# Second-layer attention: values products grouped two key tiles at a time, and the projection jobs moved around scores and transposes

**Profile.** One profiled execution on the slowest core, in us unless ns is written; L12 is line 12 of the kernel. 1 busy time (PEld: TensorE's weight loads), 2 busy tenths in 40 slices (PEclk: granted clock), 3 DMA queues, 4 the chain that ended last, 5 costly groups with the idle time before them and its releaser, 6 DMA issues.

```text
span 1221.4 us, 20006 instructions
## 1 busy us (share of the span) xinstructions
PE 1134.9 (93%) x7168; PEld 564.6 (46%) x7168; DVE 846.3 (69%) x1828; ACT 792.5 (65%) x1772; POOL 104.8 (9%) x171
## 2 busy tenths in 40 slices
PE   4799999998798899999999999999999999998975
PEld 2334343444354354544544564434454456554633
DVE  4888989856553477766666777866657676896753
ACT  3277767776645676777577757776757775776530
POOL 6110110112121000000000000000000000000000
PEclk9999999999988999999999999999999999999998
DMA  3412130213200000000000000000000000000000
GB/s 100 98 40 55 56 100 22 75 35 87 75 17 2 1 2 1 1 1 1 1 1 1 2 1 1 1 1 10 1 1 1 1 1 1 1 2 1 10 0 18
DMA packets 17481, 25.10 MB, mean 21 GB/s; under 512 B 5352, under 2 KB 9448, under 8 KB 17000
## 3 DMA queue, kind: packets, MB, share of 16 engines
q1 hardware_dynamic: 15912, 22.00, 7.0%
q0 software_dynamic: 1472, 1.82, 0.5%
HBM read 7.72 MB, written 1.05 MB: 7 GB/s over the span
## 4 chain that ended last, share of the span: by engine, by line
PE 80%; DVE 9%; ACT 5%; issue 3%; POOL 1%; DMA 1%; SPq 1%; DVEq 0%; ACTq 0%; POOLq 0%
PE ps_a L951 14%; PE ps_o L995 10%; PE ps_g L748 8%; PE ps_b L965 8%; PE ps_o L929 6%; PE ps_o L999 4%; PE ps_g L870 3%; PE ps_b L891 3%; PE ps_a L908 3%; PE ps_g L758 3%; PE ps_g L781 3%; PE ps_g L848 3%; PE ps_b L974 2%; DVE neg L1331 2%; PE ps_a L891 2%
## 5 line engine op out<-in xcount | busy, mean ns | idle before, releaser
L1107 ACT ACTIVATE p_t<-ps_b 128x512 f32<-128x512 f32 x320 | 177.6, 598 | 158.8 <-PE ps_b L965 106.9
L1062 ACT ACTIVATE p_t<-ps_a 128x512 f32<-128x512 f32 (+1 forms) x384 | 207.6, 593 | 103.2 <-PE ps_a L908 100.4
L1342 DVE TENSOR_REDUCE neg_max<-ps_a 128x2 f32<-128x1024 f32 (+1 forms) x192 | 207.1, 1079 | 54.5 <-PE ps_a L951 52.4
L951 PE MATMUL ps_a<-k,q 64*128 64x512 f32 (+1 forms) x1024 | 196.8, 480 | 2.6 <-ACT p L1086 2.6
L1086 ACT ACTIVATE p<-ps_a,neg_max 128x512 f32<-128x512 f32 x256 | 173.8, 690 | 6.8 <-DVE neg_max L1342 6.7
L995 PE MATMUL ps_o<-p_t,v 128*64 128x512 f32 x512 | 138.1, 618 | 0.0
L965 PEld LDWEIGHTS ps_b<-ident_r,p_r 128*128 128x128 f32 x1024 | 94.8, 141 | 93.5 <-issue 61.6
L951 PEld LDWEIGHTS ps_a<-k,q 64*128 64x128 f32 x1024 | 75.9, 186 | 119.0 <-issue 101.6
L748 PE MATMUL ps_g<-h_t,w 128*128 128x512 f32 x216 | 122.5, 649 | 4.6 <-DVE q_parts L1285 2.8
L1331 DVE TENSOR_REDUCE neg<-ps_b 128x1 f32<-128x512 f32 x171 | 112.2, 684 | 10.3 <-PE ps_b L891 9.5
L1353 DVE TENSOR_SCALAR p<-p,r_sum 128x512 f32<-128x512 f32 x256 | 116.1, 496 | 4.6
(11 more groups left out here) (125 smaller groups left out, 1445.2 us busy)
## 6 DMA issues: line engine op xcount, KB each, us to landing
q<-q_parts SPq DMA_DIRECT2D x128, 64.0 KB, 2.1
k<-k_parts SPq DMA_DIRECT2D x64, 64.0 KB, 2.0
w<-wimg_dram SPq DMA_DIRECT2D x2, 1024.0 KB, 5.3
k<-k_parts SPq DMA_DIRECT2D x64, 19.2 KB, 1.8
w<-wimg_dram SPq DMA_DIRECT2D x1, 1088.0 KB, 5.5
xs<-x_dram POOLq DMA_DIRECT2D x4, 256.0 KB, 4.2
out_dram<-xs SPq DMA_DIRECT2D x4, 256.0 KB, 2.2
w<-wimg_dram SPq DMA_DIRECT2D x1, 960.0 KB, 5.3
```

What stands on the lines that cost most here:

```text
L951: last = pe.matmul(ps_a[:, 2 * (n % 2) + e, nk * pp:nk * pp + nk], q1[64 * e:64 * e + 64, par, pp, 128 * i:128 * i + 128], k1[64 * e:64 * ...
L1062: act.activation(p_t[0:kn, m % NPT, 2 * pp + e, :], ps_a[0:kn, n % 3, :], ACT.Exp).then_inc(exp0_done[e], 1)
L1107: act.activation(p_t[:, 2 * par + half, :, cols], ps_b[:, half, :].rearrange("k (n q) -> k n q", n=4), ACT.Copy).then_inc(pt_copied, 1)
L1342: dve.tensor_reduce(neg_max[:, n % NR, :, 0:np_], ps_a[:, banks, 0:np_ * nk].rearrange("q e (p k) -> q e p k", p=np_), AX.X, ALU.max, nega ...
```

**Timings so far.**

| | before |
|---|---|
| median of 3 runs | 1231.19 us (1229.87 to 1234.25) |
| profiled execution, its own time | 1223.19 us |
| its span | 1221.4 us |
| TensorE (PE) busy | 1134.9 us, 93% |
| TensorE weight loads (PEld) busy | 564.6 us, 46% |
| VectorE (DVE) busy | 846.3 us, 69% |
| ScalarE (ACT) busy | 792.5 us, 65% |
| GpSimd (POOL) busy | 104.8 us, 9% |
| chain that ended last | PE 80%, DVE 9%, ACT 5%, issue 3% |

**Computes.**

```python
def _attn(xq, xc, Wq, Wk, Wv, Wo, bo):
    B, N, _ = xq.shape
    S = xc.shape[1]
    q = (xq @ Wq).reshape(B, N, HEADS, D_HEAD)
    k = (xc @ Wk).reshape(B, S, HEADS, D_HEAD)
    v = (xc @ Wv).reshape(B, S, HEADS, D_HEAD)
    scale = D_HEAD ** (-0.5)
    scores = jnp.einsum('bnhd,bshd->bhns', q, k) * scale
    attn = jax.nn.softmax(scores, axis=-1)
    out = jnp.einsum('bhns,bshd->bnhd', attn, v).reshape(B, N, HEADS * D_HEAD)
    return out @ Wo + bo
...
x = _attn(_ln(x, g1, b1), _ln(x, g1, b1), Wq1, Wk1, Wv1, Wo1, bo1) + x
x = _attn(_ln(x, g2, b2), context, Wq2, Wk2, Wv2, Wo2, bo2) + x
x = _geglu_ff(_ln(x, g3, b3), Wp, bp, Wf, bf) + x
```

**Change tried.** For the slots of the second layer, TensorE's order in a slot becomes: in every second slot the values products of two tiles of keys, one behind the other (none in the slots between); then the scores; the job at the even place; the transposes; the job at the odd place. The values of a unit start one slot later, and the copy of their result keeps its slot. In the first layer's slots the order stays. ScalarE takes out the even job ahead of copying the transposed probabilities, and no longer behind. A run of slots is delayed in steps of two, so that it starts at an even distance from the first.

```diff
 def values_from(r, s):
-    return START[r] + QT * (s + 1) + LAG_C
+    return START[r] + QT * (s + 1) + LAG_C + 1
...
-        delays[late] += 1
+        delays[late] += 2
...
 def copy_at(g):
 
     for r in range(FIRST_1, len(RUNS)):
-        u, rest = divmod(g - values_from(r, 1), QT)
-        if rest == 0 and 0 <= u < units(r) and (is_own(r) or u == units(r) - 1):
+        u, rest = divmod(g - values_from(r, 0), QT)
+        if rest == QT - 1 and 0 <= u < units(r) and (is_own(r) or u == units(r) - 1):
             return r, u
     return None
...
                 if exponents_at(g):
                     exponent_scores(*exponents_at(g))
-                if slot_at(g):
-                    scores(*slot_at(g))
-                if slot_at(g - LAG_T):
-                    r, _, _, n = slot_at(g - LAG_T)
-                    prob_transposes(r, n)
-                for job in jobs_at(2 * g):
-                    product(job)
+                if g < START[FIRST_1]:
+                    for job in jobs_at(2 * g):
+                        product(job)
                 for r, g4, kt, half in values0_at(g):
                     values0(r, g4, kt, half)
-                if values_at(g):
-                    values(*values_at(g))
+                if g >= START[FIRST_1]:
+                    if (g - START[FIRST_1]) % 2 == 0:
+                        for slot in (g, g + 1):
+                            if values_at(slot):
+                                values(*values_at(slot))
+                    if slot_at(g):
+                        scores(*slot_at(g))
+                    for job in jobs_at(2 * g):
+                        product(job)
+                    if slot_at(g - LAG_T):
+                        r, _, _, n = slot_at(g - LAG_T)
+                        prob_transposes(r, n)
                 for job in jobs_at(2 * g + 1):
                     product(job)
...
                 if slot_at(g - LAG_E):
                     exps(*slot_at(g - LAG_E))
+                evict(2 * g)
                 if slot_at(g - LAG_C):
                     copy_transposed(*slot_at(g - LAG_C))
-                evict(2 * g)
```

**Forecast.** TensorE was taken to bound the second layer, so only costs between its groups could change: 10 us from grouping plus 6 from odd jobs less 4 for the shared bank, 12 us saved, giving 1219 us, range 1208 to 1233.

**Effect.** Slower: a run takes 1.1% more time than it did.

| | before | after |
|---|---|---|
| median | 1229.3 us of 10 runs (1222.7 to 1234.5) | 1244.76 us of 10 runs (1236.0 to 1251.1) |
| ratio | | 1.0108, 95% interval 1.0075 to 1.0141 |
| profiled execution, its span | 1223.19 us, 1221.4 us | 1244.56 us, 1242.7 us |
| TensorE busy | 1134.9 us | 1138.2 us |
| VectorE, ScalarE busy | 846.3, 792.5 us | 847.6, 776.4 us |

What follows compares the result with a forecast made beforehand.

Steps and rivals of the forecast that it cites:

- TensorE bounds the second layer: From 600 to 700 us TensorE is busy all 100 us at full clock; only what it pays between its groups can change.
- Each change of tiling costs about 0.16 us, and grouping saves one in two slots (10 us): In self-attention, two slots have five changes of tiling instead of six; 64 pairs at 0.16 us save 10 us.
- Odd jobs save another 6 us, as they stand behind full-width transposes: In self-attention, about 40 odd jobs each save one change of tiling of 0.16 us, having stood behind a values product.
- The shared bank costs 4 us (0.2 us on 20 slots): Odd jobs come only the transposes' 0.71 us after the even job's end, not a 1.01 us values product; 4 us lost.
- Cross-attention gains nothing: In cross-attention the values product is full-width already, so grouping was to save 0 us there.
- The strongest way to slower: Values bursts and ScalarE's order delay scores, 0.2 us over 192 slots: 38 us less 16 gained, 1253 us; slower 0.12.

**Why the prediction was wrong.**

The forecast was 1219 us, as 10 us saved by grouping, 6 us saved around odd jobs and 4 us lost to the shared bank. Measured were 1244.8 us against 1229.3, 1.1% slower.

The main cause: a slot has up to two jobs, the even and the odd, and all share one PSUM bank. In the old order a values product stood between the two, and it covered the time in which the even job's result leaves the bank. The change took it away and left only the transposes there. With the jobs moved and the values single between transposes and odd job the kernel took 1231.1 us, as before; with the same jobs and the single values at the start of the slot 1249.6 us. That one move costs 18.6 us, and the grouping itself gives 4.9 us of it back.

- **TensorE bounds the second layer.** Right, but it left out that TensorE was only full because that product hid the shared bank. TensorE's busy time went from 1134.9 to 1138.2 us, its idle time from 86.5 to 104.5.
- **Each change of tiling costs about 0.16 us, and grouping saves one in two slots (10 us).** The size is right where nothing else is in the way: two slots without an odd job take 7.38 us with a pair of values and 7.52 with the same jobs and single values, 0.14 us less, which would be 9 us over 64 pairs. In all it gave 4.9 us. Of the rest, 2.5 us went at the first GELU inside attention, where two slots took 12.6 us with the pair and 10.2 with single values. The Trainium skill, "TensorEngine Tiling (Array Packing)", section "Key Properties", says that a change of tiling mode drains the array; the 1.01 us from a product to a successor of another tiling, against 0.86 us to one of the same, agree.
- **Odd jobs save another 6 us, as they stand behind full-width transposes.** This failed. In two self-attention slots with an even job and an output projection each, the two took 11.88 us against 11.58 before, though quiet pairs became 0.24 us shorter. What the spared tiling change gives was more than eaten: against single values ahead of the odd job each such slot is 0.20 us longer. The timetable also has 47 odd jobs there, not 40.
- **The shared bank costs 4 us (0.2 us on 20 slots).** This is the term that turned the sign. By the timetable 63 slots have two jobs, 34 in self-attention and 29 in cross-attention. With single values moved from between the jobs to the start of the slot, the 34 became 6.7 us longer in all and the 29 became 14.5 us longer, 0.20 and 0.50 us each, and the slots with fewer jobs didn't: 21 us instead of 4. The traces show the same. The odd job starts 1.81 us behind the even one in both kinds of attention; in cross-attention, without the wait, it would be 1.34 us, and only 0.31 of the 0.47 us shows as a wait.
- **Cross-attention gains nothing.** Nearly right, but it wasn't asked what it loses. With the grouping in self-attention only, the kernel took 1225.9 us (ratio to before 0.999), and the four cross-attention runs came back from 253.9 to 240.9 us (before 242.6). Self-attention as a whole came out even, 507.7 us after and 507.8 before.
- **GELU was not in the sum.** ScalarE's GELU with a table load on each side is 4.5 us long. Before, 3.35 us of TensorE's own work lay between the start of the load and the product that needs GELU in the first such place; after, less work lay there, TensorE waited 2.47 us, its clock fell, and the two slots were 3.0 us longer. Where the last cross-attention run has a GELU, an odd job waited 5.06 us, against 3.68 before. With the products behind GELU put a slot later the kernel took 1249.0 us, since the scores then waited for ScalarE instead. So this part is seen in the traces and wasn't removed by an experiment.
- **The strongest way to slower** was named as ScalarE and the bursts of values holding up the scores by their banks. That wasn't it: the waits of the scores are 2.4 us in all in the second layer, against 2.6 before, and with the bursts the kernel was 4.9 us faster than with single values at the start of each slot.

What stays open is the last 60.8 us, 5.3 us more than before. TensorE's idle time there grew from 17.4 to 20.4 us, as the last feed-forward products have fewer values products between them. The rest goes with the granted clock, 0.86 over the last 62 us where it was 0.92 over the last 61 before. How much of either the change causes isn't shown: with cross-attention's values at their old place the end took 55.7 us in one kernel and 59.9 in another, with the same idle time and a clock of 0.91 and 0.83.

**What to carry to other kernels.**

When an engine shows no idle time, ask of each group that you move what it was covering: between two users of one PSUM bank there has to be as much other work as the first result takes to leave. Here the second user started 1.81 us after the first, a product of 0.86 us, so that was about 0.95 us, and transposes of 0.7 us were too little. Count the places where two such users meet in a slot from the schedule itself: 20 were guessed where there are 63, at 0.2 us where cross-attention pays 0.5, and so 4 us stood in the sum for 21. Group where the grouping saves something and the gap is free (self-attention without odd jobs, 0.14 us a pair here), and leave the filler where it saves nothing.

**What the runs showed of the hardware.**

- A product of 512 columns in float32 stands 0.86 us ahead of a successor of the same tiling and 1.01 to 1.06 us ahead of one of another.
- A wait of 0.31 us went with 0.47 us between the starts of two products, 1.81 against 1.34 us.
- A wait of 2.47 us was followed by a granted clock of 0.68 over the next 2.2 us, at the lower level of 1.2 GHz for most of them; 16 records that took 2.02 us before took 3.00 us. A wait of 2.33 us, 70 us earlier in the same trace, was followed by none.
- A table load of ScalarE took 1.28 us, and the activation behind it started 1.30 us after the load began. A GELU of 1.91 us with a load on each side so blocked the engine for 4.5 us.
